# Key masses one by one, two output copies on ScalarE, and a shorter output step in a fused attention and MLP kernel

## What was changed

VectorE takes the key masses sample by sample, two samples ahead of the loop, where it took them in pairs. GpSimd scales the values sample by sample: samples 4 and 5 after the difference of sample 0, sample 6 after that of sample 2, sample 7 after that of sample 3. ScalarE copies the products of samples 2 and 3. `head_out` loses one of its three instructions on VectorE, and the two additions of the value bias become one.

```diff
-        MASS_AT = {0: 1, 1: 2, 3: 3}
+        MASS_AHEAD = 2
-        OUT_ON_DVE = {0, 1, 2, 3}
+        OUT_ON_DVE = {0, 1}
+        SCALE_AT = {0: (4, 5), 2: (6,), 3: (7,)}
...
 # GpSimd, body
                 if out_:
                     add_bias(it)
                     scale_values(it, 0)
+                    scale_values(it, 1)
                 if proj:
                     normalise1(it + 2, range(3))
                 if out_:
-                    scale_values(it, 1)
+                    scale_values(it, 2)
                 if proj:
                     normalise1(it + 2, range(3, NR))
                 if out_:
-                    scale_values(it, 2)
-                if score:
-                    difference(it + 1, 0)
-                if out_:
                     scale_values(it, 3)
-                if score:
-                    for s in range(1, G - 1):
+                for s in range(G):
+                    if score:
+                        if s == G - 1 and out_:
+                            pool.wait_ge(x2_ready, (it + 1) * NR)
                         difference(it + 1, s)
                     if out_:
-                        pool.wait_ge(x2_ready, (it + 1) * NR)
-                    difference(it + 1, G - 1)
+                        for n in SCALE_AT.get(s, ()):
+                            scale_values(it, n)
...
 # VectorE, values
-                for i in range(2):
-                    last = dve.tensor_tensor(vw[0:S, 2 * k + i, :, 0:HD],
-                                             bank(b, C, S, i * C).rearrange("p (h d) -> p h d", d=HD),
-                                             w.v_bias[0:S].rearrange("p (h d) -> p h d", d=HD), ALU.add)
-                last.then_inc(v_ready, 1)
+                dve.tensor_tensor(vw[0:S, 2 * k:2 * k + 2, :, 0:HD],
+                                  bank(b, 2 * C, S).rearrange("p (s h d) -> p s h d", s=2, d=HD),
+                                  w.v_bias[0:S].rearrange("p (h d) -> p h d", d=HD).unsqueeze(1
+                                  ).to_broadcast([S, 2, NH, HD]), ALU.add).then_inc(v_ready, 1)
...
 # VectorE, head_out
-                dve.tensor_scalar(osum[0:S, s % 2, :], pv[:, :, HD], 1e-12, None, ALU.max).then_inc(osum_ready, 1)
-                dve.wait_ge(osum_ready, it * G + s + 1)
-                dve.reciprocal(osum[0:S, s % 2, :], osum[0:S, s % 2, :]).then_inc(orec_ready, 1)
+                dve.reciprocal(osum[0:S, s % 2, :], pv[:, :, HD]).then_inc(orec_ready, 1)
...
-                dve.tensor_tensor(o[0:S, s % 4, :].rearrange("p (h d) -> p h d", d=HD), pv[:, :, 0:HD],
-                                  osum[0:S, s % 2, :].unsqueeze(2).to_broadcast([S, NH, HD]), ALU.mult
-                                  ).then_inc(o_ready, 1)
+                dve.scalar_tensor_tensor(out=o[0:S, s % 4, :].rearrange("p (h d) -> p h d", d=HD),
+                                         in0=osum[0:S, s % 2, :].unsqueeze(2).to_broadcast([S, NH, HD]), scalar=1e12,
+                                         in1=pv[:, :, 0:HD], op0=ALU.min, op1=ALU.mult).then_inc(o_ready, 1)
...
 # VectorE, body
                 for t in (2, 3) if down else ():
                     result(it - 1, t)
+                if out_:
+                    key_mass(it, 1)
...
-                    if out_ and s in MASS_AT:
-                        key_mass(it, MASS_AT[s])
+                    if out_ and s + MASS_AHEAD < G:
+                        key_mass(it, s + MASS_AHEAD)
```

More of the change, by code:

```diff
@@ L753, in transformer @@
         pv_done, outT_ready, out_tr = sem("pv_done"), sem("outT_ready"), sem("out_tr")
-        osum_ready, orec_ready, o_ready = sem("osum_ready"), sem("orec_ready"), sem("o_ready")
+        orec_ready, o_ready = sem("orec_ready"), sem("o_ready")
         pad_ready = sem("pad_ready")
@@ L887, in _, with scale_values @@
             pool.memset(vw_all[:, :, NH * VD:VW], 0.0).then_inc(pad_ready, 1)
[L889 to L895, removed]
+            def scale_values(it, s):
+                pool.wait_ge(rm_ready, it * G + s + 1)
+                pool.tensor_tensor(vw[0:S, s, :, 0:HD], vw[0:S, s, :, 0:HD],
+                                   vw[0:S, s, :, HD:VD].to_broadcast([S, NH, HD]), ALU.mult).then_inc(vw_ready, 1)
             def difference(g, s):
@@ L1189, in result, with key_mass @@
                                   ).then_inc(y_ready, 1)
[L1191 to L1205, removed]
+            def key_mass(it, s):
+                at = slice(s % 2 * NH, (s % 2 + 1) * NH)
+                place = mass[0:S, s // 2 % 2, at]
+                if s % 2 == 0:
+                    dve.wait_ge(a_ready, it * HV + s // 2 + 1)
+                    dve.wait_ge(v_ready, it * 4 + s // 2 + 1)
+                dve.tensor_reduce(place, sc[0:S, s, :].rearrange("p (h q) -> p h q", q=S), AX.X, ALU.add
+                                  ).then_inc(mass_ready, 1)
+                dve.wait_ge(mass_ready, it * G + s + 1)
+                dve.reciprocal(vw[0:S, s, :, HD], place).then_inc(rm_ready, 1)
             def weighted_out(it, s):
```

## What the kernel has to compute

```python
q = _l2norm(to_heads(q)); k = _l2norm(to_heads(k)); v = to_heads(v)
cos = jnp.einsum('bhsd,bhtd->bhst', q, k)
g_dist = jnp.arccos(jnp.clip(cos, -1.0 + EPS, 1.0 - EPS))
attn_score = (1.0 + g_dist) ** (-D_INTRINSIC - ALPHA)
n_r = jnp.sum(attn_score, axis=-1)
n_c = jnp.sum(attn_score, axis=-2)
k_tilde = (n_r ** (-A))[..., :, None] * attn_score * (n_c ** (-A))[..., None, :]
probs = k_tilde / jnp.maximum(jnp.sum(k_tilde, axis=-1, keepdims=True), 1e-12)
out = jnp.einsum('bhst,bhtd->bhsd', probs, v)
h = h + (out @ w_out.T + b_out)
h = h + mlp(layernorm(h))     # silu(x @ w_gate) * (x @ w_up) @ w_down
```

## Where the time went without the edit

| | |
|---|---|
| median of 3 runs | 1001.99 us (1000.81 to 1004.78) |
| profiled execution, its own time / span in the profile | 1002.96 us / 1001.0 us |
| TensorE (PE) busy | 787.9 us, 79% |
| VectorE (DVE) busy | 627.0 us, 63% |
| ScalarE (ACT) busy | 644.6 us, 64% |
| GpSimd (POOL) busy | 495.9 us, 50% |
| chain that ended last, by engine | PE 38%, DVE 23%, ACT 14%, POOL 3% |
| mean granted clock of TensorE | 0.896 |

### Its profile

One profiled execution on the slowest core, in us unless ns is written; L12 is line 12 of the kernel. 1 busy time (PEld: TensorE's weight loads), 2 busy tenths in 40 slices (PEclk: granted clock), 3 DMA queues, 4 the chain that ended last, 5 costly groups with the idle time before them and its releaser, 6 DMA issues.

```text
span 1001.0 us, 17710 instructions
## 1 busy us (share of the span) xinstructions
PE 787.9 (79%) x7154; PEld 654.0 (65%) x7154; DVE 627.0 (63%) x1369; ACT 644.6 (64%) x690; POOL 495.9 (50%) x433
## 2 busy tenths in 40 slices
PE   4978562665188988898989788979888898979788
PEld 3854221453167776687768677867777687868587
DVE  0555633264297578657865975697579658866652
ACT  0212130369968896789778868977896789779220
POOL 3033323487166556646754575475556643744021
PEclk9989665768569999999999999999998999889879
DMA  9830001201001100100010011000000000010000
GB/s 301 290 109 1 0 11 34 63 1 32 0 2 32 33 2 28 41 24 1 28 64 1 29 32 33 1 29 33 33 1 29 32 2 1 28 33 1 28 1 28
DMA packets 23314, 36.89 MB, mean 37 GB/s; under 512 B 1425, under 2 KB 20497, under 8 KB 23105
## 3 DMA queue, kind: packets, MB, share of 16 engines
q1 hardware_dynamic: 21344, 29.40, 8.8%
q0 software_dynamic: 1888, 6.36, 2.0%
HBM read 30.05 MB, written 10.75 MB: 41 GB/s over the span
## 4 chain that ended last, share of the span: by engine, by line
PE 38%; DVE 23%; ACT 14%; issue 4%; POOL 3%; DVEq 1%; DMA 0%; SPq 0%; POOLq 0%; ACTq 0%
PE ps L1381 11%; DVE key_mass L1197 6%; PE ps L1442 4%; DVE scores L1163 4%; PE ps L1297 4%; PE ps L1399 4%; PE ps L1316 3%; PE ps L1422 3%; DVE stats L1111 3%; ACT scores L1019 3%; ACT scores L1022 3%; PE ps L1412 3%; PE ps L1345 2%; ACT scores L1040 2%; ACT scores L1037 2%
## 5 line engine op out<-in xcount | busy, mean ns | idle before, releaser
L900 POOL TENSOR_TENSOR scores<-ln_one_plus_cos,scores 82x1312 f32<-82x1312 f32 x64 | 190.4, 2986 | 64.7 <-DVE h_in L1148 42.4
L1197 DVE TENSOR_REDUCE key_mass<-scores 82x16 f32<-82x1312 f32 x64 | 94.9, 1482 | 32.5 <-ACT scores L1040 32.5
L893 POOL TENSOR_TENSOR v_weighted<-v_weighted 82x256 f32<-82x256 f32 x64 | 39.1, 611 | 142.2 <-DVE v_weighted L1200 142.1
L1163 DVE TENSOR_SCALAR scores<-ps 82x1312 f32<-82x1312 f32 x64 | 96.4, 1506 | 18.4 <-PE ps L1316 18.3
L1381 PE MATMUL ps<-x2T,w_gate_up 128*128 128x328 f32 x384 | 94.7, 328 | 15.3 <-DVE oT L1179 11.4
L1179 DVE TENSOR_TENSOR oT<-ps,oT 128x328 f32<-128x328 f32 x96 | 47.6, 496 | 88.2 <-ACT oT L1031 87.4
L1316 PE MATMUL ps<-qT,kT 32*82 32x164 f32 x1024 | 60.3, 356 | 45.1 <-DVE scores L1163 43.1
L1381 PE MATMUL ps<-x2T_lo,w_gate_up 128*128 128x328 f32 x384 | 90.6, 318 | 5.6 <-DVE x2T_lo L1141 5.6
L915 POOL CAST hidden_high<-oT 128x328 fp32r<-128x328 f32 x64 | 29.3, 457 | 127.7 <-DVE oT L1183 127.7
L1381 PE MATMUL ps<-x2T,w_gate_up_lo 128*128 128x328 f32 x384 | 90.4, 316 | 0.0
L988 ACT ACTIVATE ln_one_plus_cos<-scores 82x1312 f32<-82x1312 f32 x64 | 82.4, 1287 | 7.8 <-POOL scores L900 6.2
(11 more groups left out here) (200 smaller groups left out, 2060.1 us busy)
## 6 DMA issues: line engine op xcount, KB each, us to landing
h_in<-tokens SPq DMA_DIRECT2D x8, 640.0 KB, 4.4
h_bias<-tokens SPq DMA_DIRECT2D x8, 640.0 KB, 4.4
out<-h SPq DMA_DIRECT2D x8, 640.0 KB, 3.4
tokens<-in_txt SPq DMA_DIRECT2D x1, 4928.0 KB, 35.9
patches<-in_patches SPq DMA_DIRECT2D x1, 2304.0 KB, 22.3
patches<-in_patches SPq DMA_DIRECT2D x1, 1536.0 KB, 17.4
h_in<-tokens SPq DMA_DIRECT2D x8, 128.0 KB, 4.4
h_bias<-tokens SPq DMA_DIRECT2D x8, 128.0 KB, 4.3
```

The source lines that it names most:

```text
L900: pool.tensor_tensor(sc[0:S, s, :], lnp[0:S, s % 2, :], sc[0:S, s, :], ALU.subtract).then_inc(x_ready, 1)
L1163: dve.tensor_scalar(sc[0:S, s, :].rearrange("p (b n) -> p b n", b=4), ps[0:S, 0:4, 0:2 * PAIR], -1.0 + COS_EPS, 1.0 - COS_EPS, ALU.max, AL ...
L1197: dve.tensor_reduce(mass[0:S, k % 2, at], sc[0:S, 2 * k + i, :].rearrange("p (h q) -> p h q", q=S), AX.X, ALU.add).then_inc(mass_ready, 1)
```

## A guess before measuring

VectorE was taken to bound the stretch, and the changed scaling order to close a loop through three engines. Seven rounds growing up to 2 us, less 2 for the last, give 12 us: 1014 us, range 1003 to 1023.

## Timing with the edit

Slower: a run takes 3.3% more time than it did.

The changed kernel takes 1035.58 us (median of 4 runs, 1033.28 to 1037.89) against 1002.00 us (4 runs): a ratio of 1.0331, with a 95% interval of 1.0305 to 1.0358. It is slower, as forecast, but by 33.6 us where 12 were forecast. The profiled execution has a span of 1031.4 us against 1001.0 us.

The account below looks back on a forecast made before the run.

Parts of the forecast that it names:

- the growth of a round: Each of seven rounds with scores grows by 1.7 to 2 us, as scores, values and projection stand behind product 7 on TensorE.
- the clock: On TensorE in rounds with scores: waiting may lower the granted clock and add "a little more" to the growth; no size given.
- the round that it was counted from: One round of the kernel before, VectorE nearly gapless from 551 to 580 us, sample 7's product ending at 585.66 us.
- a gain on VectorE: About 3.5 us a round off VectorE: eight clamps of 0.15 us, two copies of 0.4 us, some waiting at the end.
- the circle and its length: Loop through ScalarE, GpSimd and TensorE: 7.2 us a turn, 14.4 for two; sample 7's product ends at 587.3 to 587.7 us.
- the last round: The round without differences, at the end, gains some 2 us.

## Review

### Why the prediction had the right side and the wrong size

**The main cause is where GpSimd scales the values of samples 6 and 7.** The change put these scalings behind the differences of samples 2 and 3. ScalarE takes the logs for those differences only after it has copied the products of samples 5 and 6, and TensorE can't make products 6 and 7 before the scaling. So three engines, each in its own program order, go round a circle twice in every round: product 5, copy, logs 2, difference 2, scaling 6, product 6, copy, logs 3, difference 3, scaling 7, product 7. With only these two scalings put one difference earlier, and every other part of the change left in, the kernel took 990.0 us instead of 1035.6. With only them moved, in the kernel before, it took 1056.5 us instead of 1002.1.

**The step that failed is the growth of a round.** The forecast was that each of the seven rounds with scores grows by 1.7 to 2 us, "a little more if the waiting lowers the granted clock". They grew by 4.8 us each in the mean: the sum of their first parts, up to the table load that opens the MLP, went from 448.5 to 482.3 us. The mechanism was right; two terms of that growth were wrong, the clock and the round that it was counted from. They stand below, after what held.

**Right: a gain on VectorE, though a smaller one.** The forecast was that key masses one by one, fewer copies and a shorter output step take about 3.5 us a round from VectorE, with product 5 through 28.4 us after the table load that opens the round. It ended 28.1 us after it in three of the seven rounds (28.1 to 29.7 in all), where in the round that the forecast was read from it had ended at 30.65 us (30.6 to 34.2 in all), 2.6 us later. The gain is real, and with the two scalings one difference earlier it shows: the kernel at 990.0 us is 1.1% under the kernel before (ratio 0.9854 to 0.9921), and its seven rounds took 434.4 us instead of 448.5, 2.0 us less each.

**Right: the circle and its length.** The forecast counted 7.2 us a turn, 14.4 us for two, from copy 0.44, logs 2.4, difference 3.0, scaling 0.6 and product 0.75 us, with up to 0.4 us more for the whole. With TensorE kept at full clock by matmuls put into its waits, the two turns took 14.76 us. They took 15.58 us in the changed kernel, where products 6 and 7 ran for 1.32 and 0.99 us in place of 0.77.

**Wrong: the clock, called "a little more".** This term got no size and is missing from the sum. After TensorE has waited 3.9 us for scaling 6, and about 2 us for scaling 7, the granted clock is 0.50 for a stretch, the 1.2 GHz level, and matmuls behind the waits are on the path. Between product 7 and the projection, where 3.3 us stood before, 3.3 us passed in two of the seven rounds and 4.6 to 5.7 us in the other five. With the waits filled by matmuls whose result is overwritten, the kernel took 1024.9 us instead of 1035.6: filling gave back 10.7 us of the 33.6. The Trainium skill, "TensorE: Matmul & The Clock Gate", in the section on HAM oscillation, describes this: a wait for data puts the array back to its slow level, so that the next tile starts cold. The trace agrees: 0.50 after an idle of 3.91 us.

**Wrong: the round that was taken as the standard.** The forecast compared its circle with one round of the kernel before and multiplied by seven. That round held 3 us at a granted clock of 0.51 of its own, behind product 5. Its first part, up to the MLP's table load, took 66.3 us, and four rounds of seven took 66.3 to 66.4; but two others took 64.8 and 65.0 us, with their slow stretch ahead of product 5. (The seventh is shorter by its work and took 53.3.) With TensorE kept busy in the waits, the typical round came out at 68.0 us, 1.6 to 1.7 us over the 66.3, just the 1.7 to 2 us of the forecast; against the two short rounds it is 3 us and more. Two of its own rounds took 69.6 and 69.9 us, each with 3.4 us at a granted clock of 0.50 about 13 us after its table load. In all, its seven rounds grew by 20.1 us (448.5 to 468.6), in its fastest execution, where 14 were forecast.

**Luck: the last round.** It has no differences, so no circle, and was forecast to gain some 2 us from VectorE's shorter work. From its table load to the end of the program it took 89.8 us instead of 91.9, but the gain lies elsewhere: the round itself, up to the MLP's table load, took 43.3 us both times, and the 2 us came in the MLP behind it, which the change doesn't touch, with the same 252 matmuls at a mean granted clock of 0.95 instead of 0.89. Of three other kernels with the changed program of VectorE two took 48.6 and 48.5 us in that MLP, like the kernel before with 48.5, and one 46.5.

**What stands against the rival causes.** Neither ScalarE's two extra copies nor the single key masses are the loss, as the kernel that took 990.0 us has both. Nor is GpSimd too busy: it worked for 495.6 us against 495.9 before, and with GpSimd's program left alone and the logs of sample 3 put ahead of the copy of product 6 on ScalarE, which cuts the second turn only, the kernel took 1016.1 us.

Open is why the clock fell in some rounds and not in others of one and the same kernel; no run here isolates that.

### What to carry to other kernels

When work is moved behind another instruction on an engine that runs in order, ask what that instruction waits for, and follow the answer through every engine until it ends or comes back to the work itself. If it comes back, one turn is the sum of its instructions whatever the engines' busy shares say; here moving the work one position earlier broke it. And where a new wait falls on TensorE, put a price on the matmuls behind it at the half clock, which was 10.7 of 33.6 us here, and compare with several rounds of the kernel before, not with one.

### What the runs showed of the hardware that was not expected

The clock fell after short waits too: in the kernel before no single idle stretch of TensorE between 564 and 578 us was over 1.95 us, with 9.35 us busy of 14, and the next 3 us ran at a granted clock of 0.51. Two kernels whose last round holds the same 424 matmuls ran it at mean granted clocks of 0.82 and 0.96, in 47.1 and 43.3 us, so a round that an edit doesn't touch can still move by 4 us. And waits can be cheaper when filled: 60 matmuls a round whose result is overwritten made the changed kernel 10.7 us faster.
